# Four query projections of the next block moved from late to middle steps in three of eight blocks

## The diff under test

In blocks w = 3, 5 and 6 the query groups d = 0 to 3 of block w + 1 move from steps 54 to 57 to steps 19, 21, 23 and 25; d = 4 to 7 stay at 58 to 61. The first half of the query weights is then also loaded earlier. No operation is added or removed.

```diff
         post_groups(put, w - 1, 2 if w == 4 else 0)
         if w < 7 and w != 4:
             for d in range(8):
-                put(54 + d, "grp", "Q", w + 1, d, 0)
+                put(19 + 2 * d if w in (3, 5, 6) and d < 4 else 54 + d, "grp", "Q", w + 1, d, 0)
```

## The program it belongs to

```python
def attn(x, w_in, b_in, w_out, b_out):
    x_proj = (x @ w_in.T + b_in).reshape(b, l, h, -1)
    q, k, v = jnp.split(x_proj, 3, axis=-1)
    att = jnp.einsum('blhd,bmhd->blmh', q, k) * scale
    att = jax.nn.softmax(att, axis=2)
    opt = jnp.einsum('blmh,blhd->blhd', att, v).reshape(b, l, d)
    return opt @ w_out.T + b_out
def ffn(x, W_r, W_k, W_v, mu_r, mu_k):
    x_prev = jnp.concatenate([jnp.zeros((B, 1, C), x.dtype), x[:, :-1, :]], axis=1)
    xr = mu_r * x + (1.0 - mu_r) * x_prev
    xk = mu_k * x + (1.0 - mu_k) * x_prev
    r = jax.nn.sigmoid(xr @ W_r.T)
    return r * (jnp.square(jax.nn.relu(xk @ W_k.T)) @ W_v.T)
x = x + attn(_layernorm(x), ...)
x = x + ffn(_layernorm(x), ...)
```

## The kernel as it stood

| what | value |
|---|---|
| median of the timed runs | 1582.63 us |
| the profiled execution, its span | 1577.97 us, 1576.4 us |
| TensorE matmul busy | 1257.8 us (80%) |
| VectorE busy | 1388.1 us (88%) |
| ScalarE busy | 1329.1 us (84%) |
| GpSimd busy | 752.5 us (48%) |
| chain that ended last | issue 31%, PE 29%, DVE 20%, POOL 11%, ACT 5% |

### One profiled run, no edit

How to read it: one execution, slowest core, us unless ns; L and a number is a source line. 1 busy time by engine, 2 the same in 40 slices (tenths; PEclk the granted TensorE clock), 3 DMA queues, 4 the chain that set the end, 5 groups by cost and what they waited for, 6 DMA issues and landing times.

```text
span 1576.4 us, 24998 instructions; the slowest of 8 cores (1568.7 to 1576.4 us)
## 1 busy us (share of the span) xinstructions
PE 1257.8 (80%) x5952; PEld 418.4 (27%) x5952; DVE 1388.1 (88%) x2338; ACT 1329.1 (84%) x1515; POOL 752.5 (48%) x840
## 2 busy tenths in 40 slices
PE   3676679869896998669898799759885899789848
PEld 2221223223231332213232233213221232223214
DVE  5699999899899899899999799889988899889974
ACT  5689989889789899889889799879988899889842
POOL 3211102695038652495135942396137851397472
PEclk9877989979898999869999999859996899989969
DMA  8999377687854344513752237412643144233632
GB/s 241 188 177 163 75 137 175 121 140 131 247 109 133 107 155 147 121 34 108 225 123 81 77 128 189 110 33 96 226 108 80 54 160 152 70 102 107 207 115 79
DMA packets 156112, 206.17 MB, mean 131 GB/s; under 512 B 123139, under 2 KB 123139, under 8 KB 143110
## 3 DMA queue, kind: packets, MB, share of 16 engines
q1 hardware_dynamic: 154438, 185.71, 41.0%
q0 software_dynamic: 1536, 18.88, 10.1%
HBM read 170.99 MB, written 37.76 MB: 132 GB/s over the span
## 4 chain that ended last, share of the span: by engine, by line
issue 31%; PE 29%; DVE 20%; POOL 11%; ACT 5%; DMA 3%; DVEq 1%; SPq 0%; POOLq 0%; ACTq 0%
PE pacc L652 21%; DVE srow L676 7%; PE sg L584 7%; DVE srow L672 6%; POOL x_r L1028 3%; ACT srow L795 2%; DVE st L694 2%; DMA wbuf<-wscr 2%; DVE st L695 2%; PE pacc L643 1%; POOL xrT L971 1%; POOL optT L1035 1%; POOL xkT L983 1%; POOL rs_t L936 1%; ACT tmp L859 1%
## 5 line engine op out<-in xcount | busy, mean ns | idle before, releaser
L795 ACT ACTIVATE srow<-srow,nm 128x2048 f32<-128x2048 f32 x404 | 808.5, 2004 | 79.4 <-DVE srow L676 78.9
L676 DVE TENSOR_SCALAR_CACHE_REDUCE srow<-sg,nm 128x1024 f32<-128x1024 f32 x404 | 506.9, 1281 | 40.7 <-PE sg L584 37.7
L584 PE MATMUL sg<-kb,qb 64*128 64x512 bf16 x2048 | 345.0, 417 | 228.6 <-DVE srow L676 97.1
L672 DVE TENSOR_SCALAR_CACHE_REDUCE srow<-sg 128x1024 f32<-128x1024 f32 x404 | 483.8, 1221 | 29.2 <-PE sg L584 22.5
L795 ACT ACTIVATE x_ln<-x_ln,nm 128x2048 f32<-128x2048 f32 x108 | 216.9, 2008 | 53.6 <-DVE x_ln L676 53.6
L652 PE MATMUL pacc<-wbuf,optT 128*128 128x512 bf16 x928 | 229.3, 392 | 1.7
L652 PE MATMUL pacc<-hT,wbuf 128*128 128x512 bf16 x768 | 199.3, 406 | 8.4 <-DMA wbuf<-wscr 3.3
L1021 POOL TENSOR_TENSOR opb<-tmp,alpha 128x512 bf16<-128x512 f32 x56 | 58.1, 1042 | 285.7 <-DVE alpha L760 219.0
L584 PEld LDWEIGHTS sg<-kb,qb 64*128 64x128 bf16 x2048 | 64.5, 96 | 480.1 <-issue 480.1
L676 DVE TENSOR_SCALAR_CACHE_REDUCE x_ln<-sg,nm 128x1024 f32<-128x1024 f32 x108 | 138.6, 1283 | 29.2 <-PE sg L584 26.6
L652 PE MATMUL pacc<-xkT,wbuf 128*128 128x512 bf16 x544 | 140.7, 405 | 22.2 <-ACT tmp L868 16.0
(11 more groups left out here) (92 smaller groups left out, 1373.5 us busy)
## 6 DMA issues: line engine op xcount, KB each, us to landing
wbuf<-wscr SPq DMA_DIRECT2D x91, 1024.0 KB, 6.2
x_r<-x_in SPq DMA_DIRECT2D x50, 512.0 KB, 8.6
out_tm<-x_r SPq DMA_DIRECT2D x64, 256.0 KB, 2.7
wscr<-wpk POOLq DMA_DIRECT2D x14, 1024.0 KB, 12.7
hscr<-kb SPq DMA_DIRECT2D x24, 256.0 KB, 8.7
x_ln<-x_in SPq DMA_DIRECT2D x8, 512.0 KB, 11.9
srow<-x_in SPq DMA_DIRECT2D x6, 512.0 KB, 17.5
srow<-wscr SPq DMA_DIRECT2D x3, 1024.0 KB, 6.0
```

What stands on the lines that cost most here:

```text
L584: mm = e.matmul(sg[(2 * n + ab) % 3][:, h * 512:(h + 1) * 512], qb[r0:r0 + 64, qo:qo + 128], kb[r0:r0 + 64, ko + h * 512:ko + (h + 1) * 51 ...
L672: e.tensor_scalar(s_rows(r, 0), src, 1.0, BIG, op0=OP.mult, op1=OP.min, accum_out=col).then_inc(s_row, 1)
L676: e.tensor_scalar(s_rows(r, 1), src, 1.0, nm[:, (r % 4) * 2:(r % 4) * 2 + 1], op0=OP.mult, op1=OP.min, accum_out=col).then_inc(s_row, 1)
L795: e.activation(s_full(r), s_full(r), AF.Exp, bias=nm[:, (r % 4) * 2 + 1:(r % 4) * 2 + 2], scale=-1.0, accum_out=zb[:, zc:zc + 1]).then_inc ...
```

## Measured

New time over old: 1.005, so close to no change.

The changed kernel took 1585.87 and 1589.29 us in its undisturbed runs (two others, 1625.11 and 1674.01 us, had one die at a lower clock; such runs are left out here and below). The kernel before took 1577.95 to 1582.98 us in four runs; the two medians are 5.4 us apart, the two profiled runs (1577.95 and 1585.87 us) 7.9 us. The ratio of the changed kernel to the kernel before is 1.005, 95% interval 1.0028 to 1.0072: slower by about half a per cent. Forecast were 1586.6 us and slower.

The account below looks back on a forecast made before the run. The prediction took GpSimd to end the gap (0) and VectorE to pace the late steps. Three blocks times (2.07 - 0.27) is 5.4 us, taken as 4 us slower: 1586.6 us, range 1580.0 to 1593.0.

Parts of the forecast that it names:

- The gap: Steps receiving the moved groups: GpSimd's mixes end them, so gain 0, with up to 2 us per block of loss.
- two cases: In the gap: moved groups hold the clock up, gain 0; or run at half clock, the wait covering the first 1.7 us.
- The size of the late loss: Late steps: three blocks times (2.07 - 0.27) is 5.4 us, of which 4 us were taken.
- 2.07 us of VectorE's wait: First remaining query group at half clock, 3.60 us instead of 1.89: VectorE idle 2.07 us behind it per block.
- 0.27 us of gain: Late steps, VectorE setting the pace: taking four groups away gives at most 0.27 us per block, 0.8 us in all.
- the dip: Clock falling in steps 54 to 57, scores alone for about 10 us; it may miss a block or cost less.
- The rival: Not slower: clock holds through steps 54 to 57, only 0.8 us stays, 1581.8 us; chances within 0.2% 0.39, faster 0.13.

## Review

### Why the prediction was right

**The main cause of the outcome: the clock falls in the emptied steps.** With the four query groups gone, steps 54 to 57 of the three blocks hold score matmuls alone. In the changed kernel's block 5 the granted clock is 0.50, the 1.2 GHz level, from 1120 to 1132 us, where it was 1.00 before; the scores of steps 55 to 58 take 1.03 or 1.04 us instead of 0.61, and the first query group left takes 3.60 us instead of 1.90. The late steps (54 to 64) of the three blocks grew together from 74.39 to 81.47 us, 7.08 of the 7.97 us that the kernel lost between its first and last row. Leaving the groups out altogether cost the same (ratio to the kernel before 1.0061, interval 1.0038 to 1.0083), and filling the emptied steps of the changed kernel with matmuls that nobody reads took the loss away (1.0004, interval 0.9992 to 1.0016). So the loss comes from the clock of TensorE, and not from the groups' new place, a load or another engine's work.

The Trainium skill's page "TensorE: Matmul & The Clock Gate" states in its section "Wait — 56ns, not 53.3ns?" that 512-column matmuls in a row start 426.7 ns apart at the lower clock and 215.7 ns apart at the upper. The trace of the changed kernel agrees: in the first query group left in block 5 the matmuls start 427 ns apart, in the next one 216 ns.

**The gap was put at nothing: right, and for the reason given.** The gap is steps 18 to 29, which had no group before; the prediction said that GpSimd's token-shift mixes end that stretch whatever TensorE does. From its first mix to VectorE's first row of step 38, the time was 49.8 us (49.78 to 49.84) in each of the three blocks on all eight cores, in the kernel before, in the changed one and in one whose gap was filled with extra matmuls. That last kernel reached step 30 some 2.4 us sooner in each block and waited it all out: VectorE stood idle 4.37 us at one place of block 5, and the ratio was 1.0011 (0.9994 to 1.0028). GpSimd's start, too, stayed where it was, 6.1 to 6.6 us behind the start of step 18 (6.3 to 6.6 before). The prediction had two cases, moved groups that hold the clock up and moved groups that run at half clock; both came. Around the second moved group, which ran at half clock (3.60 us in block 5), step 21 took 3.9 to 4.0 us instead of 2.64; in the steps behind it the clock was up, and steps 18 to 30 became 1.13 us shorter in the three blocks together, steps 30 to 38 1.08 us longer. That the wait would also have covered a longer gap, as the prediction held, no run shows, since the gap did not get longer.

**The size of the late loss: the mechanism was right, the sum too small.** Forecast were 2.07 us of VectorE's wait less 0.27 us of gain, 1.8 us per block or 5.4 in all, of which 4 us were taken. Measured were 2.36 us per block, 7.08 in all. By the spacing of VectorE's steps, mean over cores and the three blocks: 1.94 us at the first remaining query group; 0.75 us at steps 55 to 57, whose scores alone at half clock give 2.64, 2.58 and 2.64 us per step where 2.41, 2.29 and 2.41 stood before, a term that the prediction left out; 0.16 us at the last two steps; and -0.49 us at steps 59 to 61, where ScalarE no longer holds up VectorE (2.53 and 2.56 us for the first two before, 2.43 and 2.34 after, in block 6). So the gain passed the bound of 0.27 us: the prediction took VectorE to set the pace there and read the bound from VectorE's idle time, but before, ScalarE was busy 12.00 of 12 us from 1132 to 1144 us, and its Exp and query eviction together came every 2.55 us, as VectorE's steps there did. In the changed kernel with its late steps filled the gain was 0.41 us per block. The trimming from 5.4 to 4 us, in case the dip missed a block, was not needed: step 58 took 3.93 to 4.52 us instead of 2.29 in all three blocks and on all eight cores.

The time itself proves little: the range, 1580.0 to 1593.0 us, also held the 1581.8 us of the outcome without a dip, and the forecast of 4 us lost is less than the 5.4 us between the medians and the 7.9 us between the profiled runs. The traces are what confirms the mechanism.

**The rival did not come.** Not slower would have needed a full clock through steps 54 to 57. After the last group before them ended (1116.36 us in block 5), one score step still ran at full clock, and the next, at 1119.77 us, at half. With the four groups left out altogether, two score steps did and the third, 6.4 us after that end, ran at half.

**Left open.** Steps 54 to 62 of the last block, which the diff does not touch, took 26.74 us instead of 25.82. Step 0 of the blocks behind the three took 14.08 us in all instead of 12.46, with its first group of matmuls wholly at half clock (3.59 us) on nearly all cores, where the kernel before had 1.90 to 3.59 us. Both grew, too, in the changed kernel whose late steps were filled (26.78 and 13.88 us), whose total is that of the kernel before, so the emptied steps are not what makes them longer; the cause stays open.

### What to carry to other kernels

A group of matmuls can be worth its place for the clock, so before moving one away, look at what stays behind. Here four steps with short matmuls alone were enough for the clock to fall, the next long group ran at half clock, and with VectorE almost always busy there no wait hid it. Before filling a gap, see which engine ends it; here GpSimd started at the same time with the same work, and the end did not move whether the gap was left, filled with four groups or filled throughout. Work that nobody reads, placed on TensorE alone, told the clock from the loads, the evictions and the new place in one run.

### What the runs showed of the hardware

TensorE was never idle for over 2.34 us between matmuls in the emptied late steps of the changed kernel's block 5, and its clock fell all the same, from 1.00 to 0.50, with only score steps 2.6 to 3 us apart. In the gap of the same block the clock had fallen to 0.50 before the second moved group (3.60 us), one step in two holding a group; from 1036 to 1048 us, with the third and fourth moved group, it was 1.00.

```profile
1036.00:1048.00 12.00, 6.57 (x36) 2.06 (x36) 12.00 (x23) 10.71 (x12) 12.00 (x12) 1.00 0.24 89
```

VectorE, at 12.00 of 12, has no wait there, and still the time gained is given back to GpSimd a few steps later (steps 18 to 30 of the three blocks 1.13 us shorter, steps 30 to 38 1.08 us longer).
